# Transposes set one by one between matmuls in a routed gated feed-forward kernel

## The chip, the cores and the metric

The kernel runs on one core of a Trainium2 chip. The metric is the device time of one execution in microseconds; lower is better. Before the change it is 193.89 us (median of 3 runs, 193.79 to 194.16).

TensorE (PE) multiplies, VectorE (DVE), ScalarE (ACT) and GpSimd (POOL) do the rest, SyncE (SP) only starts transfers. Each engine has its own instruction queue, worked off in order, and the engines meet at semaphores, which this kernel sets and waits for by hand.

## What is computed

```python
x = x.reshape(2048, 512)                       # 4 x 512 tokens
n = layernorm(x)
for e in range(4):                             # token t belongs to one expert, by its token id
    W = ctx[e]                                 # 512 x 512; gate, up and down weight are the same array
    g = silu(n @ W.T);  u = n @ W.T
    y = (g * u) @ W.T
    out = where(expert == e, y, out)
x = x + out
bw = where(weight >= 0, 1, -1) * mean(|weight|, axis=1)
x = x + layernorm(x) @ bw.T + bias
```

## The kernel before

Tokens are sorted by expert into 16 tiles of 128 rows (`xs`). A tile at the border of two experts is worked on once for each of them, so there are 16 + 3 = 19 **items** (`NI`), each a pair of tile and expert read from small tables (`item_tile`, `item_expert`). Each 512 x 512 product is split into a high and a low fp32r part: `z` and `y` take 4 blocks of 3 matmuls (hi x hi, hi x lo, lo x hi), the last layer's `m` takes 4 blocks of 2. Every matmul is 128 x 128 against 512 columns.

The stages of an item i are:

- ACT `norm1(i)` (L345 to L349) writes the centred rows `h`; PE `transpose1(i)` (L703) turns `h` into the bank `ps_hT` with four 128 x 128 transposes; ACT copies it to `hT_hi`, and DVE `rest` (L559) makes `hT_lo = ps_hT - hT_hi`.
- PE `product1(i)` (L724) makes `z` in `ps_z`; ACT `make_silu` (L351), DVE `gate(i)` (L588) write the gated tile `gu`.
- PE `transpose_g(i)` (L732) turns `gu` into `ps_gT` with four transposes; ACT and DVE make `gT_hi` and `gT_lo` of it.
- PE `product2(i)` (L741) makes `y` in `ps_y`; DVE `residual(i)` (L563) adds it to the tile's rows.
- `LAG` = 5 items later the finished tile goes through the same steps for the last layer: `stats2`, `norm2`, `transpose2` into `ps_h2T`, `h2T_hi`, `h2T_lo`, `product3` into `ps_m`, `scale`, and on POOL the bias, the sum and the scatter to memory.

All orders are written out by hand in one `body(i)` per engine, for i = 0 to 17; item 18 and the last tiles have code of their own. PE's `body(i)` (L763) does z(i), the transposes of `h` for item i+1, the transposes of `h2` for tile i-5, y(i-1), the transposes of `gu` for item i, and m(i-5). There is no m before i = 5 and none at i = 17. For i = 5 and 6 (`late`) the transposes of `h2` stand in the middle of y. For i = 1 and 3 weight transposes stand ahead of y.

Two waits matter for what follows. `norm1(j)` overwrites the single buffer `h`, so it waits for the transposes of item j-1 (L348). And `residual(j)` overwrites rows of `xs` that the norm of a later item may still have to read, as a border tile belongs to several items, so it waits on `s_h` until norm1(j+3) is through:

```python
def residual(j, tile, ps=ps_y):
    dve.wait_ge(s_h, min(j + E, NI))      # E = 4: norm1(j + 3) has ended
    at_least(dve, s_x1, j)
    at_least(dve, s_y, j + 1)
```

Of the kernel before, what the change touches and what calls it, by code (L numbers as in the profile page):

```python
# [20 lines left out]
P = 128  # L21
# [19 lines left out]
def xattn_ffn(nc, x, token_ids, ctx_w, weight, bias, out):  # L41
# [4 lines left out]
    with ctx:  # L46
# [287 lines left out]
        @block.scalar  # L334
        def _(act):
            a = nc.scalar

            def prep_hi(w, blocks=range(KD)):
                for k in blocks:
                    n = prep_no[w, k]  # L340
                    act.wait_ge(s_prep_ps, n + 1)
                    at = (w * KD + k) * D
                    a.activation(ct_hi[:, at:at + D], prep_banks[n][:], ACT.Copy).then_inc(s_prep_hi, 1)

            def norm1(j):  # L345
                tile = load(act, item_tile, j, NT - 1)
                act.wait_ge(s_stats1, j + 1)
                at_least(act, s_hT_ps, j)  # L348
                a.activation(h[:], tile_of(xs, tile), ACT.Identity, bias=mv1[:, j, 0:1], scale=-1.0).then_inc(s_h, 1)  # L349

            def make_silu(i):  # L351
                if i == 0:
                    act.wait_ge(s_table, 1)
                act.wait_ge(s_rs1_in, i + 1)
                act.wait_ge(s_z, i + 1)
                a.activation(silu[:], ps_z[:], ACT.Silu, scale=rs1_in[:, i:i + 1]).then_inc(s_silu, 1)  # L356

            def make_gT_hi(i, hi):
                at_least(act, s_gT_ps, i + 1)
                a.activation(hi[:], ps_gT[:], ACT.Copy).then_inc(s_gT_hi, 1)  # L360

            def make_h2T_hi(j):
                at_least(act, s_h2T_ps, j + 1)
                at_least(act, s_m, j)
                a.activation(h2T_hi[:], ps_h2T[:], ACT.Copy).then_inc(s_h2T_hi, 1)

            def norm2(j):
                act.wait_ge(s_stats2, j + 1)
                at_least(act, s_h2T_ps, j)
                a.activation(h2[:], tile_of(xs, j), ACT.Identity, bias=mv2[:, j, 0:1], scale=-1.0).then_inc(s_h2, 1)  # L370

            def body(i):
                if has(i, NI):
                    make_silu(i)
                if has(i + 1, NI):
                    at_least(act, s_hT_ps, i + 2)
                    a.activation(hT_hi[:], ps_hT[:], ACT.Copy).then_inc(s_hT_hi, 1)
                if has(i - LAG, NT):
                    make_h2T_hi(i - LAG)
                if i in PREPS:  # L380
                    prep_hi(PREPS[i])
                if i == SIGNS:
                    for k in range(KD):
                        act.wait_ge(s_sign_ps, k + 1)
                        a.activation(half_sign[:, k], sign_banks[k][:].bitcast(f16)[:, 0:D], ACT.Copy)\
                         .then_inc(s_sign, 1)
                if has(i + 2, NI):
                    norm1(i + 2)
                if has(i, NI):
                    make_gT_hi(i, gT_hi)  # L390
                if has(i - LAG + 1, NT) and i != LAST_ITEM - 1:
                    norm2(i - LAG + 1)
                if i in (1, 2):

                    act.wait_ge(s_nat[WEIGHT], 16)
                    for b in (FIRST_HALF, SECOND_HALF)[i - 1]:

                        a.activation(silu[:], nat[:, WEIGHT, b], ACT.Abs, scale=2.0 / D,
                                     accum_out=row_abs[:, b:b + 1]).then_inc(s_row_abs, 1)
                        act.wait_ge(s_row_abs, b + 1)  # L400

            act.wait_ge(s_route, R["ones"])

            a.activation(silu[:, 0:1], ones[:, 0:1], ACT.Silu).then_inc(s_table, 1)

            act.wait_ge(s_iotas, 1)
            act.wait_ge(s_route, R["lane"])
            for c in range(ACT_CHUNKS):
                a.activation(lane_off[:, c], iota_lane[:], ACT.Abs, bias=lane[:, NC - ACT_CHUNKS + c:][:, 0:1],
                             scale=-1.0).then_inc(s_lane_off, 1)  # L410
            act.wait_ge(s_lane_off, ACT_CHUNKS)
            a.activation(lane_hot[:, NC - ACT_CHUNKS:], lane_off[:], ACT.Relu, bias=ones[:, 0:1],
                         scale=-1.0).then_inc(s_lane_hot, 1)
            prep_hi(0)
            prep_hi(1)
            act.wait_ge(s_item_tile, 1)
            norm1(0)
            act.wait_ge(s_hT_ps, 1)
            a.activation(hT_hi[:], ps_hT[:], ACT.Copy).then_inc(s_hT_hi, 1)
            norm1(1)  # L420
            for i in range(LAST_ITEM):
                body(i)
            make_silu(LAST_ITEM)
            norm2(LAST_TILE - 2)
            make_gT_hi(LAST_ITEM, hT_hi)
            make_h2T_hi(LAST_TILE - 2)
            norm2(LAST_TILE - 1)
            make_h2T_hi(LAST_TILE - 1)
            norm2(LAST_TILE)
            act.wait_ge(s_h2T_ps, NT)  # L430
            act.wait_ge(s_y, LAST_ITEM)
            a.activation(gT_hi[:], ps_h2T[:], ACT.Copy).then_inc(s_h2T_hi, 1)
# [3 lines left out]
        def _(dve):  # L436
# [164 lines left out]
            def body(i):  # L601
# [4 lines left out]
                    scale(i - LAG - 1)  # L606
                if has(i, NI):
                    gate(i)
                if has(i + 1, NI):
                    rest(hT_lo, ps_hT, hT_hi, s_hT_hi, s_hT_lo, i + 1)  # L610
                if has(i - LAG, NT):
                    rest(h2T_lo, ps_h2T, h2T_hi, s_h2T_hi, s_h2T_lo, i - LAG)
                if i in PREPS:
# [9 lines left out]
                    stats1(i + 3, next_tile)  # L623
                if has(i - 1, NI):
                    residual(i - 1, prev_tile)
                if has(i - LAG + 1, NT):
                    stats2(i - LAG + 1)
                if has(i, NI):
# [44 lines left out]
        def _(pe):  # L673
# [26 lines left out]
                for _ in range(times):  # L700
                    t.matmul(ps_prep[1][:], ct_hi[:, 0:P], ct_hi[:, 0:D], start=True, stop=True)  # L701

            def transpose1(j):  # L703
                at_least(pe, s_h, j + 1)
                at_least(pe, s_hT_lo, j)
                transpose(ps_hT, lambda b: h[:, b * P:(b + 1) * P]).then_inc(s_hT_ps, 1)

            def transpose2(j):
                at_least(pe, s_h2, j + 1)
                at_least(pe, s_h2T_lo, j)  # L710
                transpose(ps_h2T, lambda b: h2[:, b * P:(b + 1) * P]).then_inc(s_h2T_ps, 1)

            def product(ps, hi, lo, expert, blocks=range(KD)):

                for k in blocks:
                    blk = slice(k * P, (k + 1) * P)
# [2 lines left out]
                    t.matmul(ps[:], hi[:, blk], c_hi, start=(k == 0), stop=False)  # L719
                    t.matmul(ps[:], hi[:, blk], c_lo, start=False, stop=False)  # L720
                    last = t.matmul(ps[:], lo[:, blk], c_hi, start=False, stop=(k == KD - 1))  # L721
                return last

            def product1(i, expert):  # L724
                at_least(pe, s_hT_lo, i + 1)
                at_least(pe, s_gu, i)
                if i < E:

                    pe.wait_ge(s_prep_lo, prep_no[i, KD - 1] + 1)
                product(ps_z, hT_hi, hT_lo, expert).then_inc(s_z, 1)  # L730

            def transpose_g(i):  # L732
                at_least(pe, s_gu, i + 1)
                at_least(pe, s_gT_lo, i)
                transpose(ps_gT, lambda b: gu[:, b * P:(b + 1) * P]).then_inc(s_gT_ps, 1)

            def start_product2(j):
                at_least(pe, s_gT_lo, j + 1)
                at_least(pe, s_x1, j)

            def product2(j, expert):  # L741
                start_product2(j)
                product(ps_y, gT_hi, gT_lo, expert).then_inc(s_y, 1)

            def product3(ps, hi, lo, blocks=range(KD), cols=slice(0, D)):

                for k in blocks:
                    blk = slice(k * P, (k + 1) * P)
                    sign = half_sign[:, k, cols]
                    t.matmul(ps[:, cols], hi[:, blk], sign, start=(k == 0), stop=False)  # L750
                    last = t.matmul(ps[:, cols], lo[:, blk], sign, start=False, stop=(k == KD - 1))  # L751
                return last

            def start_product3(j):
                if j == 0:
# [7 lines left out]
            def body(i):  # L763
# [3 lines left out]
                if has(i, NI):  # L767
                    product1(i, e_now)
                late = i in (LAG, LAG + 1)
                if has(i + 1, NI):  # L770
                    transpose1(i + 1)
                if has(i - LAG, NT) and not late:
                    transpose2(i - LAG)
                if i in PREPS:
# [7 lines left out]
                if late:  # L782

                    start_product2(i - 1)
                    product(ps_y, gT_hi, gT_lo, e_prev, FIRST_HALF)
                    transpose2(i - LAG)
                    product(ps_y, gT_hi, gT_lo, e_prev, SECOND_HALF).then_inc(s_y, 1)
                elif has(i - 1, NI):
                    product2(i - 1, e_prev)
                if has(i, NI):  # L790
                    transpose_g(i)
                if has(i - LAG, NT) and i != LAST_ITEM - 1:
                    start_product3(i - LAG)
                    product3(ps_m, h2T_hi, h2T_lo).then_inc(s_m, 1)

            pe.wait_ge(s_ident, 1)
            prep(0, range(1))
# [17 lines left out]
            e_17, e_18 = (load(pe, item_expert, j, E - 1) for j in (LAST_ITEM - 1, LAST_ITEM))  # L815
            product1(LAST_ITEM, e_18)
            start_product3(LAST_TILE - 3)
            product3(ps_m, h2T_hi, h2T_lo).then_inc(s_m, 1)
            transpose_g(LAST_ITEM)
            transpose2(LAST_TILE - 2)  # L820
            product2(LAST_ITEM - 1, e_17)
            pe.wait_ge(s_gT_lo, NI)
            product(ps_hT, hT_hi, hT_lo, e_18).then_inc(s_y, 1)
            start_product3(LAST_TILE - 2)
            product3(ps_m, h2T_hi, h2T_lo).then_inc(s_m, 1)
            transpose2(LAST_TILE - 1)
            start_product3(LAST_TILE - 1)
            product3(ps_m, h2T_hi, h2T_lo, range(1))
            transpose2(LAST_TILE)
            product3(ps_m, h2T_hi, h2T_lo, range(1, KD)).then_inc(s_m, 1)  # L830
            pe.wait_ge(s_h2T_lo, NT)
            for ps, cols in zip((ps_z, ps_gT), COL_HALVES):
                product3(ps, gT_hi, gT_lo, cols=cols).then_inc(s_m, 1)

# [15 lines left out]
```

## Time and profile before

| | |
|---|---|
| median of 3 runs | 193.89 us (193.79 to 194.16) |
| the profiled execution: its own time, its span | 193.76 us, 192.0 us |
| TensorE busy, weight loads busy | 92% and 76% of the span |
| VectorE, ScalarE, GpSimd busy | 64%, 43%, 54% |
| TensorE's share of the chain of work that ended last | 87% |
| DMA | 14.37 MB, 75 GB/s on average |

The page's slices show TensorE at nine tenths or more from about 19 us to 178 us, with the granted clock at full speed throughout. No other engine is near that. Loading of weights and rows lies in the first 35 us.

In the rows of a timeline, a line gives start, length, engine, source line, operation, output and inputs, and, in brackets, how long the engine had been idle before and who ended it. A matmul's recorded length reaches past the start of the next one, since matmuls are pipelined; the distance of two starts is what one costs.

### The profile page before, as it was taken

The numbers are of one execution on the slowest core, as the hardware profiler recorded it, in microseconds if no ns is written. First come the engines' busy times: TensorE is split into PE (matmuls) and PEld (weight loads), VectorE is DVE, ScalarE is ACT, GpSimd is POOL, SyncE is SP. The second block draws the span as 40 slices with busy tenths as digits, with TensorE's granted clock in tenths as the row PEclk, the third lists the DMA queues.
The fourth block names the chain that finished last, engine by engine and source line by source line (L and its number), as shares of the span: only waits on it lengthen the run. The fifth ranks groups of instructions, "written<-read, shape, count | busy, mean of one in ns | idle before, by whom it ended". The sixth has DMA issues, their size and how long they took to land.

```text
span 192.0 us, 3314 instructions
## 1 busy us (share of the span) xinstructions
PE 175.7 (92%) x923; PEld 145.1 (76%) x923; DVE 123.1 (64%) x257; ACT 82.4 (43%) x144; POOL 104.5 (54%) x168
## 2 busy tenths in 40 slices
PE   1589999999999999999999999999999999999740
PEld 0577988888888888888888888888888888888430
DVE  3987889565567485574848475655749474556860
ACT  3683576475445344252444434242534443141300
POOL 3668587622061937557383938466573837172630
PEclk9999999999999999999999999999999999999997
DMA  4759995520020010110101010110101010001021
GB/s 138 301 134 324 398 361 164 161 54 0 9 49 0 2 55 6 52 55 0 58 0 55 2 58 2 55 55 3 55 0 55 0 58 24 31 3 56 24 85 55
DMA packets 6176, 14.37 MB, mean 75 GB/s; under 512 B 1296, under 2 KB 1296, under 8 KB 6160
## 3 DMA queue, kind: packets, MB, share of 16 engines
q0 software_dynamic: 2560, 8.39, 12.6%
q1 hardware_dynamic: 3600, 5.78, 8.8%
q8 instruction: 9, 0.15, 0.3%
q14 instruction: 7, 0.06, 0.1%
HBM read 9.97 MB, written 4.20 MB: 74 GB/s over the span
## 4 chain that ended last, share of the span: by engine, by line
PE 87%; DVE 5%; DMA 3%; issue 1%; POOL 0%; ACT 0%; DVEq 0%
PE ps_z L719 9%; PE ps_z L720 9%; PE ps_z L721 9%; PE ps_y L719 9%; PE ps_y L720 9%; PE ps_y L721 9%; PE ps_m L750 7%; PE ps_m L751 7%; PE ps_gT L687 4%; PE ps_hT L687 4%; PE ps_h2T L687 4%; PE ps_prep L701 2%; DMA xs<-in_x,token_of 2%; PE ps_prep L687 1%; DMA tid<-in_token_ids 1%
## 5 line engine op out<-in xcount | busy, mean ns | idle before, releaser
L255 POOL TENSOR_SCALAR var<-mv 128x1 f32<-128x1 f32 x35 | 7.9, 225 | 60.2 <-DVE mv L576 51.8
L592 DVE SCALAR_TENSOR_TENSOR gu<-ps_z,rs_in,silu 128x512 f32<-128x512 f32 x19 | 14.3, 751 | 35.3 <-ACT silu L356 35.3
L356 ACT ACTIVATE silu<-ps_z,rs_in 128x512 f32<-128x512 f32 x19 | 13.1, 687 | 40.9 <-PE ps_z L721 40.0
L719 PE MATMUL ps_z<-ct_hi,hT_hi 128*128 x76 | 30.6, 403 | 0.0
L719 PE MATMUL ps_y<-ct_hi,gT_hi 128*128 x72 | 30.2, 419 | 0.0
L720 PE MATMUL ps_z<-ct_lo,hT_hi 128*128 x76 | 30.2, 397 | 0.0
L721 PE MATMUL ps_z<-ct_hi,hT_lo 128*128 x76 | 29.9, 393 | 0.0
L721 PE MATMUL ps_y<-ct_hi,gT_lo 128*128 x72 | 28.5, 395 | 0.0
L720 PE MATMUL ps_y<-ct_lo,gT_hi 128*128 x72 | 28.5, 395 | 0.0
L750 PE MATMUL ps_m<-half_sign,h2T_hi 128*128 128x512 f32 x60 | 24.9, 414 | 1.4 <-DVE h2T_lo L561 1.4
L751 PE MATMUL ps_m<-half_sign,h2T_lo 128*128 128x512 f32 x60 | 23.7, 395 | 0.0
L360 ACT ACTIVATE gT_hi<-ps_gT 128x512 fp32r<-128x512 f32 x18 | 10.8, 600 | 26.8 <-PE ps_gT L687 26.8
L257 POOL TENSOR_TENSOR rs<-var,minus_half 128x1 f32<-128x1 f32 x35 | 19.9, 568 | 2.9
L247 POOL DMA_INDIRECT xs<-in_x,token_of x16 | 16.3, 1017 | 5.1 <-issue 3.9
L275 POOL TENSOR_TENSOR xs<-xs,bias_bc 128x512 f32<-128x512 f32 x14 | 18.0, 1286 | 1.9 <-ACT h L370 1.9
L370 ACT ACTIVATE h<-xs,mv 128x512 f32<-128x512 f32 x16 | 11.6, 724 | 16.2 <-DVE mv L576 16.2
L569 DVE TENSOR_TENSOR xs<-ps_y,xs 128x512 f32 x18 | 12.4, 692 | 9.1 <-PE ps_y L721 9.0
L284 POOL TENSOR_TENSOR out_rows<-xs,scaled 128x512 f32<-128x512 f32 x14 | 18.0, 1286 | 0.0
L289 POOL DMA_INDIRECT out_rows_dram<-out_rows,token_of x14 | 15.7, 1121 | 4.0 <-POOL out_rows L284 4.0
L719 PEld LDWEIGHTS ps_z<-ct_hi,hT_hi 128*128 128x128 f32 x76 | 14.3, 188 | 3.6 <-issue 0.3
L721 PEld LDWEIGHTS ps_z<-ct_hi,hT_lo 128*128 128x128 f32 x76 | 14.3, 188 | 3.4
L720 PEld LDWEIGHTS ps_z<-ct_lo,hT_hi 128*128 128x128 f32 x76 | 14.3, 188 | 3.1
(161 smaller groups left out, 338.7 us busy)
## 6 DMA issues: line engine op xcount, KB each, us to landing
nat<-in_ctx_w SPq DMA_DIRECT2D x4, 1024.0 KB, 7.1
nat<-in_weight SPq DMA_DIRECT2D x1, 1024.0 KB, 12.8
xs<-in_x,token_of POOLq DMA_INDIRECT x16, 3.9
bias_bc<-in_bias SPq DMA_DIRECT2D x1, 256.0 KB, 12.4
alpha<-alpha_dram SPq DMA_DIRECT2D x1, 256.0 KB, 3.4
out_rows_dram<-out_rows,token_of POOLq DMA_INDIRECT x14, 2.9
tid<-in_token_ids SPq DMA_DIRECT2D x1, 8.0 KB, 1.6
alpha_dram<-row_abs SPq DMA_DIRECT2D x1, 2.0 KB, 10.9
```

The source lines that it names most:

```text
L247: pool.indirect_dma_start(out=xs[:, j * D:(j + 1) * D], out_offset=None, in_=x, in_offset=bass.IndirectOffsetOnAxis(ap=token_of[:, j:j + 1 ...
L257: g.tensor_tensor(rs[:, j:j + 1], var[:, j:j + 1], minus_half[:], ALU.pow).then_inc(s_rs, 1)
L275: g.tensor_tensor(tile_of(xs, j), tile_of(xs, j), bias_bc[:], ALU.add).then_inc(s_xb, 1)
L284: g.tensor_tensor(out_rows[half][:], tile_of(xs, j), scaled[:], ALU.add).then_inc(s_out, 1)
L289: pool.indirect_dma_start(out=out, out_offset=bass.IndirectOffsetOnAxis(ap=places, axis=0), in_=rows[:], in_offset=None).then_inc(s_scatte ...
L592: v.scalar_tensor_tensor(gu[:], ps_z[:], rs1_in[:, i:i + 1], silu[:], ALU.mult, ALU.mult)\
L687: last = t.transpose(ps[:, b * P:(b + 1) * P], src(b), identity[:])
L719: t.matmul(ps[:], hi[:, blk], c_hi, start=(k == 0), stop=False)
L720: t.matmul(ps[:], hi[:, blk], c_lo, start=False, stop=False)
L721: last = t.matmul(ps[:], lo[:, blk], c_hi, start=False, stop=(k == KD - 1))
L750: t.matmul(ps[:, cols], hi[:, blk], sign, start=(k == 0), stop=False)
L751: last = t.matmul(ps[:, cols], lo[:, blk], sign, start=False, stop=(k == KD - 1))
```

## The change

PE: the four transposes of `h` for item i+1 leave their place between z(i) and y(i-1). One now stands behind each of the four blocks of y(i-1), also in the two late items. The four transposes of `gu` for item i leave their place between y(i-1) and m(i-5); one stands behind each block of m(i-5). Where there is no m, they stay a group of four behind y. The transposes of `h` for item 1, at i = 0, stay where they were. The number of matmuls and transposes is the same, and every transpose that waits for something does so at the first of its four, as before.

ACT: the copy to `hT_hi` moves from ahead of `make_h2T_hi` and of the weight copies to just ahead of `norm1(i+2)`. DVE: the making of `hT_lo(i+1)` moves from behind `gate(i)` to behind `residual(i-1)`. POOL and SP are not touched.

```diff
 ACT body(i)
                     make_silu(i)
-                if has(i + 1, NI):
-                    at_least(act, s_hT_ps, i + 2)
+                if i == 0:
+                    act.wait_ge(s_hT_ps, 2)
                     a.activation(hT_hi[:], ps_hT[:], ACT.Copy).then_inc(s_hT_hi, 1)
...
+                if i > 0 and has(i + 1, NI):
+                    act.wait_ge(s_hT_ps, i + 2)
+                    a.activation(hT_hi[:], ps_hT[:], ACT.Copy).then_inc(s_hT_hi, 1)
                 if has(i + 2, NI):
                     norm1(i + 2)
 DVE body(i)
                     gate(i)
-                if has(i + 1, NI):
-                    rest(hT_lo, ps_hT, hT_hi, s_hT_hi, s_hT_lo, i + 1)
+                if i == 0:
+                    rest(hT_lo, ps_hT, hT_hi, s_hT_hi, s_hT_lo, 1)
...
                     residual(i - 1, prev_tile)
+                if i > 0 and has(i + 1, NI):
+                    rest(hT_lo, ps_hT, hT_hi, s_hT_hi, s_hT_lo, i + 1)
 PE
-            def product(ps, hi, lo, expert, blocks=range(KD)):
+            def product(ps, hi, lo, expert, blocks=range(KD), next_item=None):
...
                     last = t.matmul(ps[:], lo[:, blk], c_hi, start=False, stop=(k == KD - 1))
-                return last
+                    if k == KD - 1:
+                        last.then_inc(s_z if ps is ps_z else s_y, 1)
+                    if next_item is not None:
+                        transpose1(next_item, (k,))
...
                     last = t.matmul(ps[:, cols], lo[:, blk], sign, start=False, stop=(k == KD - 1))
-                return last
+                    if k == KD - 1:
+                        last.then_inc(s_m, 1)
+                    if gate_of is not None:
+                        transpose_g(gate_of, (k,))
 PE body(i)
-                if has(i + 1, NI):
-                    transpose1(i + 1)
+                if i == 0:
+                    transpose1(1)
...
-                    product2(i - 1, e_prev)
-                if has(i, NI):
-                    transpose_g(i)
+                    product2(i - 1, e_prev, next_item=i + 1)
                 if has(i - LAG, NT) and i != LAST_ITEM - 1:
                     start_product3(i - LAG)
-                    product3(ps_m, h2T_hi, h2T_lo).then_inc(s_m, 1)
+                    product3(ps_m, h2T_hi, h2T_lo, gate_of=i)
+                else:
+                    transpose_g(i)
```

`transpose1` and `transpose_g` take the blocks they are to do; the waits stand at block 0, the signal at block 3.

On PE, at the end of a y product with an m product behind it, before (the last matmul of y, the transposes of `gu`, the first matmuls of m):

```order
L721 MATMUL ps_y<-ct_hi,gT_lo 128x512
L687 MATMUL ps_gT<-ident,gu 128x128 [waits s_gT_lo,s_gu]
L687 MATMUL ps_gT<-ident,gu 128x128 x3
L750 MATMUL ps_m<-half_sign,h2T_hi 128x512 [waits s_scaled,s_h2T_lo]
L751 MATMUL ps_m<-half_sign,h2T_lo 128x512
L750 MATMUL ps_m<-half_sign,h2T_hi 128x512
```

and now, from the last block of y on:

```order
L728 MATMUL ps_y<-ct_hi,gT_hi 128x512
L729 REGISTER_ALU
L729 MATMUL ps_y<-ct_lo,gT_hi 128x512
L730 MATMUL ps_y<-ct_hi,gT_lo 128x512
L713 MATMUL ps_hT<-ident,h 128x128
L766 MATMUL ps_m<-half_sign,h2T_hi 128x512 [waits s_scaled,s_h2T_lo]
L767 MATMUL ps_m<-half_sign,h2T_lo 128x512
L749 MATMUL ps_gT<-ident,gu 128x128 [waits s_gT_lo,s_gu]
L766 MATMUL ps_m<-half_sign,h2T_hi 128x512
L767 MATMUL ps_m<-half_sign,h2T_lo 128x512
L749 MATMUL ps_gT<-ident,gu 128x128
```

The last transpose of `h` for item i+1 comes right behind the last matmul of y(i-1); in the code before it had come ahead of the whole of y(i-1).

On ACT, in one body with a tile in the last layer (`h` at L349 is norm1, `h` at L370 is norm2), before:

```order
L356 ACTIVATE silu<-ps_z,rs_in 128x512 [waits s_z,s_rs1_in]
L377 ACTIVATE hT_hi<-ps_hT 128x512 [waits s_hT_ps]
L365 ACTIVATE h2T_hi<-ps_h2T 128x512 [waits s_m,s_h2T_ps]
L202 TENSOR_LOAD item_tile
L202 ISA x2
L349 ISA [waits s_hT_ps,s_stats1]
L349 ACTIVATE h<-xs,mv 128x512
L360 ACTIVATE gT_hi<-ps_gT 128x512 [waits s_gT_ps]
```

and now:

```order
L356 ACTIVATE silu<-ps_z,rs_in 128x512 [waits s_z,s_rs1_in]
L365 ACTIVATE h2T_hi<-ps_h2T 128x512 [waits s_m,s_h2T_ps]
L389 ACTIVATE hT_hi<-ps_hT 128x512 [waits s_hT_ps]
L202 TENSOR_LOAD item_tile
L202 ISA x2
L349 ISA [waits s_hT_ps,s_stats1]
L349 ACTIVATE h<-xs,mv 128x512
L360 ACTIVATE gT_hi<-ps_gT 128x512 [waits s_gT_ps]
```

The copy `hT_hi` and `h2T_hi` have changed places; norm1 (L349) stood and stands behind both.

On DVE, in the same body, before (the ISA row at L569 holds the waits of the residual):

```order
L592 SCALAR_TENSOR_TENSOR gu<-ps_z,rs_in,silu 128x512 [waits s_gT_ps,s_silu]
L561 TENSOR_TENSOR hT_lo<-ps_hT,hT_hi 128x512 [waits s_hT_hi]
L561 TENSOR_TENSOR h2T_lo<-ps_h2T,h2T_hi 128x512 [waits s_h2T_hi]
L555 ISA [waits s_rows9]
L555 BN_STATS bn<-xs 128x6
L557 BN_AGGR mv<-bn 128x2 [waits s_bn1]
L569 ISA [waits s_y,s_x1,s_h]
L569 TENSOR_TENSOR xs<-ps_y,xs 128x512
L574 BN_STATS bn<-xs 128x6 [waits s_x1]
```

and now:

```order
L595 SCALAR_TENSOR_TENSOR gu<-ps_z,rs_in,silu 128x512 [waits s_gT_ps,s_silu]
L564 TENSOR_TENSOR h2T_lo<-ps_h2T,h2T_hi 128x512 [waits s_h2T_hi]
L558 ISA [waits s_rows9]
L558 BN_STATS bn<-xs 128x6
L560 BN_AGGR mv<-bn 128x2 [waits s_bn1]
L572 ISA [waits s_y,s_x1,s_h]
L572 TENSOR_TENSOR xs<-ps_y,xs 128x512
L564 TENSOR_TENSOR hT_lo<-ps_hT,hT_hi 128x512 [waits s_hT_hi]
L577 BN_STATS bn<-xs 128x6 [waits s_x1]
```

`hT_lo` went from the place behind the gate to the place behind the residual and its waits.

## Rows read from the trace of the kernel before

**Rows 1.** Busy time by stretch, one steady item: PE, PEld, DVE, ACT, POOL, granted clock

```profile
105.05:113.83 8.78, 8.78 (x45) 7.23 (x44) 5.61 (x11) 3.70 (x7) 5.36 (x9) 1.00 0.08 31
```

**Rows 2.** Waits of PE: total us, times, longest

```profile
PE ps_prep L687 <- DMA nat<-in_ctx_w: 2.8, 1, 2.8
PE ps_m L750 <- DVE h2T_lo L561: 1.4, 1, 1.4
```

**Rows 3.** Timeline of PE, a steady item, from y over gT and m to z

```profile
102.51 0.39 PE L721 MATMUL ps_y<-ct_hi,gT_lo 128*128 x1
102.74 0.60 PE L687 MATMUL ps_gT<-ident,gu 128*128 128x128 f32 x4
103.10 0.48 PE L750 MATMUL ps_m<-half_sign,h2T_hi 128*128 128x512 f32 x1
103.42 0.40 PE L751 MATMUL ps_m<-half_sign,h2T_lo 128*128 128x512 f32 x1
...
105.05 0.39 PE L719 MATMUL ps_z<-ct_hi,hT_hi 128*128 x1
```

**Rows 4.** Timeline of PE, the same item, from z over hT and h2T to y

```profile
107.61 0.39 PE L721 MATMUL ps_z<-ct_hi,hT_lo 128*128 x1
107.84 0.60 PE L687 MATMUL ps_hT<-ident,h 128*128 128x128 f32 x4
108.28 0.60 PE L687 MATMUL ps_h2T<-ident,h 128*128 128x128 f32 x4
...
108.96 0.40 PE L720 MATMUL ps_y<-ct_lo,gT_hi 128*128 x1
```

**Rows 5.** Timeline of PE: two matmuls of 256 columns near the end

```profile
183.47 0.28 PE L751 MATMUL ps_gT<-half_sign,gT_lo 128*128 128x256 f32 x1
183.59 0.28 PE L750 MATMUL ps_gT<-half_sign,gT_hi 128*128 128x256 f32 x1
```

**Rows 6.** Timeline of DVE and ACT in the steady item

```profile
103.16 0.69 DVE L569 TENSOR_TENSOR xs<-ps_y,xs 128x512 f32 x1 [0.35 <-PE ps_y L721]
...
108.69 0.59 ACT L377 ACTIVATE hT_hi<-ps_hT 128x512 fp32r<-128x512 f32 x1
...
109.50 0.68 DVE L561 TENSOR_TENSOR hT_lo<-ps_hT,hT_hi 128x512 fp32r<-128x512 f32 x1
...
109.91 0.72 ACT L349 ACTIVATE h<-xs,mv 128x512 f32 x1
```

**Rows 7.** Timeline: PE transposes item 0, then ACT, DVE and z(0)

```profile
16.17 0.60 PE L687 MATMUL ps_hT<-ident,h 128*128 128x128 f32 x4
...
16.81 0.60 ACT L419 ACTIVATE hT_hi<-ps_hT 128x512 fp32r<-128x512 f32 x1 [1.88 <-PE ps_hT L687]
...
17.43 0.69 DVE L561 TENSOR_TENSOR hT_lo<-ps_hT,hT_hi 128x512 fp32r<-128x512 f32 x1 [1.33 <-ACT hT_hi L419]
17.51 0.73 ACT L349 ACTIVATE h<-xs,mv 128x512 f32 x1
...
18.27 0.49 PE L719 MATMUL ps_z<-ct_hi,hT_hi 128*128 x1
...
18.60 0.40 PE L720 MATMUL ps_z<-ct_lo,hT_hi 128*128 x1
```

**Rows 8.** Timeline of DVE and ACT in items 1 and 2

```profile
32.48 0.69 DVE L569 TENSOR_TENSOR xs<-ps_y,xs 128x512 f32 x1
...
33.09 0.68 DVE L561 TENSOR_TENSOR gT_lo<-ps_gT,gT_hi 128x512 fp32r<-128x512 f32 x1
...
35.68 0.59 ACT L377 ACTIVATE hT_hi<-ps_hT 128x512 fp32r<-128x512 f32 x1
...
36.16 0.73 ACT L349 ACTIVATE h<-xs,mv 128x512 f32 x1
```

**Rows 9.** Timeline of PE in item 2, where no m product follows

```profile
38.04 0.60 PE L687 MATMUL ps_gT<-ident,gu 128*128 128x128 f32 x4
38.40 0.48 PE L719 MATMUL ps_z<-ct_hi,hT_hi 128*128 x1
```

More of the change, by code:

```diff
@@ L701, in warm, with transpose1 @@
                     t.matmul(ps_prep[1][:], ct_hi[:, 0:P], ct_hi[:, 0:D], start=True, stop=True)
[L703 to L706, printed above, removed]
+            def transpose1(j, blocks=range(KD)):
+                for b in blocks:
+                    if b == 0:
+                        at_least(pe, s_h, j + 1)
+                        at_least(pe, s_hT_lo, j)
+                    last = t.transpose(ps_hT[:, b * P:(b + 1) * P], h[:, b * P:(b + 1) * P], ident[:])
+                    if b == KD - 1:
+                        last.then_inc(s_hT_ps, 1)
             def transpose2(j):
@@ L729, in product1, with transpose_g @@
                     pe.wait_ge(s_prep_lo, prep_no[i, KD - 1] + 1)
[L730 to L735, printed above, removed]
+                product(ps_z, hT_hi, hT_lo, expert)
+            def transpose_g(i, blocks=range(KD)):
+                for b in blocks:
+                    if b == 0:
+                        at_least(pe, s_gu, i + 1)
+                        at_least(pe, s_gT_lo, i)
+                    last = t.transpose(ps_gT[:, b * P:(b + 1) * P], gu[:, b * P:(b + 1) * P], ident[:])
+                    if b == KD - 1:
+                        last.then_inc(s_gT_ps, 1)
             def start_product2(j):
@@ L739, in start_product2, with product2, product3 @@
                 at_least(pe, s_x1, j)
-            def product2(j, expert):
+            def product2(j, expert, next_item=None):
                 start_product2(j)
-                product(ps_y, gT_hi, gT_lo, expert).then_inc(s_y, 1)
-            def product3(ps, hi, lo, blocks=range(KD), cols=slice(0, D)):
+                product(ps_y, gT_hi, gT_lo, expert, next_item=next_item)
+            def product3(ps, hi, lo, blocks=range(KD), cols=slice(0, D), gate_of=None):
                 for k in blocks:
@@ L784, in body @@
                     start_product2(i - 1)
-                    product(ps_y, gT_hi, gT_lo, e_prev, FIRST_HALF)
+                    product(ps_y, gT_hi, gT_lo, e_prev, FIRST_HALF, next_item=i + 1)
                     transpose2(i - LAG)
-                    product(ps_y, gT_hi, gT_lo, e_prev, SECOND_HALF).then_inc(s_y, 1)
+                    product(ps_y, gT_hi, gT_lo, e_prev, SECOND_HALF, next_item=i + 1)
                 elif has(i - 1, NI):
-                    product2(i - 1, e_prev)
-                if has(i, NI):
-                    transpose_g(i)
+                    product2(i - 1, e_prev, next_item=i + 1)
                 if has(i - LAG, NT) and i != LAST_ITEM - 1:
                     start_product3(i - LAG)
-                    product3(ps_m, h2T_hi, h2T_lo).then_inc(s_m, 1)
+                    product3(ps_m, h2T_hi, h2T_lo, gate_of=i)
+                else:
+                    transpose_g(i)
             pe.wait_ge(s_ident, 1)
@@ L817, in _ @@
             start_product3(LAST_TILE - 3)
-            product3(ps_m, h2T_hi, h2T_lo).then_inc(s_m, 1)
+            product3(ps_m, h2T_hi, h2T_lo)
             transpose_g(LAST_ITEM)
@@ L822, in _ @@
             pe.wait_ge(s_gT_lo, NI)
-            product(ps_hT, hT_hi, hT_lo, e_18).then_inc(s_y, 1)
+            product(ps_hT, hT_hi, hT_lo, e_18)
             start_product3(LAST_TILE - 2)
-            product3(ps_m, h2T_hi, h2T_lo).then_inc(s_m, 1)
+            product3(ps_m, h2T_hi, h2T_lo)
             transpose2(LAST_TILE - 1)
@@ L829, in _ @@
             transpose2(LAST_TILE)
-            product3(ps_m, h2T_hi, h2T_lo, range(1, KD)).then_inc(s_m, 1)
+            product3(ps_m, h2T_hi, h2T_lo, range(1, KD))
             pe.wait_ge(s_h2T_lo, NT)
             for ps, cols in zip((ps_z, ps_gT), COL_HALVES):
-                product3(ps, gT_hi, gT_lo, cols=cols).then_inc(s_m, 1)
+                product3(ps, gT_hi, gT_lo, cols=cols)
 def kernel(x, itok_BxS_13_99985, ctx_2048, L0_ffn_weight, L0_ffn_bias):
```

## Prediction

> **What bounds the kernel now.** I read the busy times by stretch first. In a steady item of 8.78 us PE is busy for all 8.78 us at the full granted clock, DVE for 5.61, POOL for 5.36 and ACT for 3.70 [rows 1]. The list of PE's waits says the same of the whole run: behind the start there is one wait worth naming, 1.4 us near the end [rows 2]. So PE's own work sets the time, and anything that makes PE wait comes on top in full.
>
> Next, what the work costs, from distances of starts in the timeline. From 103.42 to 105.05 are 7 matmuls, from 105.05 to 107.61 are 11: 0.233 us each [rows 3, 4]. An item has 12 + 12 + 8 = 32 of them, 7.46 us; the rest of 8.78 us, 1.32 us, is its 12 transposes: 0.11 us each. The groups agree. From 102.51 to 103.42 lie two matmuls and 4 transposes, 0.91 - 0.47 = 0.44 us; from 107.61 to 108.96 two matmuls and 8 transposes, 1.35 - 0.47 = 0.88 us [rows 3, 4]. Twice the transposes cost twice as much, so nothing is paid for entering or leaving a group.
>
> **What the change removes.** Nothing. It moves 8 of 12 transposes per item out of groups. As a group has no fixed cost, a single one should cost 0.11 us as well. What bounds this? From below, 128 columns as the matmuls stream them: 256 columns cost 0.12 us [rows 5], half of the 512-column matmul's 0.233, so 128 would cost 0.06. From above, one whole recorded weight load left uncovered behind each single transpose: 7.23 us in 44 loads, 0.16 us [rows 1]. I take 0.11, the value of the same operation in a group, and keep 0.06 and 0.16 for the range.
>
> **What the change adds: a path that had slack loses it.** Follow hT of item i+1. Before, its transposes stood ahead of y(i-1): hT_hi at 108.69, hT_lo at 109.50 to 110.18, and z(i+1) began near 113.83 (one period of 8.78 after 105.05), so there were 3.6 us of slack [rows 3, 6]. Now the last of the four stands behind the last matmul of y. Call its start t. What must happen before z(i+1) streams, link by link:
>
> 1. The transpose ends at t + 0.27: a group of four lasts 0.60, the last starts 3 x 0.11 into it [rows 3].
> 2. ACT starts hT_hi 0.04 later: group 16.17 + 0.60 = 16.77, copy at 16.81 [rows 7]. t + 0.31.
> 3. norm1(i+2) is the next on ACT. It starts 0.70 behind the copy where the copy had been waited for (16.81, 17.51), since the tile number is loaded in between [rows 7]; 0.48 where the queue was full (35.68, 36.16) [rows 8]. ACT will now wait at every item, so 0.70. It lasts 0.73. End: t + 1.74.
> 4. Now the link that the diff doesn't show. `residual(i-1)` waits on `s_h` for (i-1)+4, which is norm1(i+2). Before, that norm had run during y (109.91 to 110.63), and the residual waited for y alone: 102.51 + 0.39 = 102.90, start 103.16, so 0.26 from release to start [rows 3, 6]. Now norm1(i+2) ends last. Residual: t + 2.00.
> 5. hT_lo(i+1) is queued behind the residual on DVE: 0.61 from start to start, as from the residual at 32.48 to gT_lo at 33.09 [rows 8], then 0.68 [rows 6]. End: t + 3.29.
> 6. z: in item 0 hT_lo ended at 17.43 + 0.69 = 18.12, and the first matmul streamed one pitch ahead of the second, 18.60 - 0.23 = 18.37 [rows 7]. So 0.25. z streams at t + 3.54.
>
> What covers this on PE? Three kinds of item:
>
> - i = 5 to 16 (12 items): behind t come the transpose 0.11, m with 8 x 0.233 = 1.87, and 4 transposes of gu 0.44, so z could stream at t + 2.42. PE waits 3.54 - 2.42 = 1.12 us. 12 x 1.12 = 13.4 us.
> - i = 1 to 4 (4 items): no m. Behind t come 0.11 + 0.44 = 0.55 (z follows the group of gT directly, 38.04 and 38.40 [rows 9]). PE waits 2.99 us. 4 x 2.99 = 12.0 us. Before, y stood between and covered it.
> - i = 17: no m, but no norm1 either, since there is no item 19. The residual starts on y alone, 0.42 after the slot where t now is (102.74 to 103.16 [rows 3, 6]); hT_lo at t + 1.03, its end t + 1.71, z at t + 1.96. PE waits 1.96 - 0.55 = 1.41 us.
>
> Sum: 13.4 + 12.0 + 1.4 = 26.8 us. Nothing later in the item swallows it: the other chains (z, silu, gate, gT; residual, stats2, norm2, h2T) start from z or from the residual. The latest of these, gT_lo(i), now ends about 1.6 us behind hT_lo, while z (2.8 us) covers it; m waits for h2T_lo, which DVE makes earlier now that hT_lo is out of its way. No queue but ACT's and DVE's is passed by a moved step: behind the waiting residual on DVE stand hT_lo, stats2 and gT_lo; behind the waiting hT_hi on ACT stand norm1, gT_hi and norm2; POOL gets its statistics later, with 3.4 us of 8.78 free [rows 1].
>
> The profiled execution is 193.76 us. 193.76 + 26.8 = 220.6; the median of the runs lies 0.13 above it: **220.7 us**.
>
> **The rivals.**
>
> *The chain without norm1.* If norm1(i+2) were not what the residual waits for last, hT_lo would start at t + 1.03 for all items and z could stream at t + 1.96. With m in between (2.42) nothing waits; the five items without m wait 1.41 each: 7.1 us, 201.0 us. Against it stands the wait itself, on the DVE row of the residual. For it: nothing but a misread count.
>
> *The clock falls.* Four pauses of PE of nearly 3 us come in the first items. The granted clock stood at 1.00 in every stretch I read between 0 and 185 us, across waits of 2.8 and 1.4 us [rows 2], though these were single. If after each of the four long pauses one z product (2.8 us) ran at 1.2 instead of 2.4 GHz, it would cost 4 x 2.8 = 11 us more: 232 us. The Trainium skill (TensorE: Matmul & The Clock Gate, "What's actually happening") says that throttled is the default and activity releases it, which is the rule by which this would happen.
>
> *Faster: single transposes get their weight load for nothing.* If a transpose between two long matmuls cost only its stream, 0.06 us, then with 12 items of 8 single transposes and 5 of 4, so 116 of them, 116 x 0.05 = 5.8 us would go: 188 us. It ends there only if the path above stays covered in all items; with the path as computed, only the three transposes ahead of t in each y count, 17 x 3 x 0.05 = 2.6 us, and it gives 218. The deciding point: z must be ready by t + 0.55 without m, and the two shortest links alone, ACT's copy of 0.59 and DVE's 0.68, are longer. The Trainium skill (same page, "Step-by-step: what each phase is for") has the queue pull the next tile's weights in under the running matmul, which would speak for this; its figure for a warm stream of 128 columns, 55.6 ns, gives the same 0.06 as an estimate.
>
> *Nothing changes.* Should hT's path be covered after all and a transpose cost 0.11, the time stays 193.9. It needs the same as above.
>
> **How the numbers follow.** Forecast as computed 0.84, the chain without norm1 0.05, the clock 0.07, faster 0.02, nothing 0.02. Within the forecast, links 3 and 4 have shorter values: 0.48 for 0.70, and release to start as quick as the 0.04 of link 2 for 0.26. If both held in 16 items it would be 16 x 0.44 = 7.0 us less, 213.7. A transpose of 0.06 takes another 2.6 off; one of 0.16 adds 17 x 3 x 0.05 = 2.6 us, and 0.1 us more on the chain adds 1.7. That spans 211 to 225. The low corner needs all of it together and the clock lies above, so I give 213 to 226. A measurement of this kernel tells 0.2%, 0.4 us, from no change. Faster 0.02, same 0.02, slower 0.96.
>
> **What would show it.** In the profile after: PE's waits have a row of ps_z for DVE hT_lo, 17 times, some 27 us in total, the longest near 3 us in items 2 to 5; steady items last 9.9 us instead of 8.78; the residual is released by ACT's h, not by ps_y; the distance from a y matmul over one transpose to the next y matmul is 0.233 + 0.11 = 0.34 us. I am wrong if the residual is still released by ps_y, if z(i+1) follows m without a gap, or if the distance over one transpose is far from 0.34.

## The result and the profile after

The changed kernel takes 221.85 us (median of 4 runs, 221.17 to 222.22), against 193.84 us of the kernel before (193.74 to 194.16): a ratio of 1.144, 95% interval 1.141 to 1.147. It is 28.0 us slower. The forecast was 220.7 us, 26.8 us slower, range 213 to 226.

The list of waits of the whole kernel, the rows that matter (engine and line, who it waited for, us in total, times, longest):

```profile
ACT hT_hi L389 <- PE ps_hT L713: 37.7, 17, 2.5
...
DVE xs L572 <- ACT h L349: 34.7, 16, 3.4
PEld ps_z L728 <- issue: 26.2, 18, 2.8
PE ps_z L728 <- DVE hT_lo L564: 20.5, 17, 2.6
...
DVE xs L572 <- PE ps_y L730: 3.2, 2, 1.6
...
PE ps_m L766 <- DVE h2T_lo L564: 1.4, 1, 1.4
```

PE had no wait behind the start but the 1.4 us near the end [rows 2]. Now it waits at 17 z products for hT_lo, and the residual (`xs`, L572) is released by ACT's `h` in 16 of its items. The page's line on the chain says the same: PE's share of it fell from 87% to 65%, DVE and ACT have 13% and 8%.

One steady item of the changed kernel, from its timeline; t is the transpose at 112.59:

```profile
112.35 0.40 PE L730 MATMUL ps_y<-ct_hi,gT_lo 128*128 x1
112.59 0.27 PE L713 MATMUL ps_hT<-ident,h 128*128 128x128 f32 x1
112.61 0.48 PE L766 MATMUL ps_m<-half_sign,h2T_hi 128*128 128x512 f32 x1
112.89 0.60 ACT L389 ACTIVATE hT_hi<-ps_hT 128x512 fp32r<-128x512 f32 x1 [2.46 <-PE ps_hT L713]
...
113.59 0.73 ACT L349 ACTIVATE h<-xs,mv 128x512 f32 x1
...
114.47 0.69 DVE L572 TENSOR_TENSOR xs<-ps_y,xs 128x512 f32 x1 [2.32 <-ACT h L349]
...
114.89 0.27 PE L749 MATMUL ps_gT<-ident,gu 128*128 128x128 f32 x1
115.08 0.68 DVE L564 TENSOR_TENSOR hT_lo<-ps_hT,hT_hi 128x512 fp32r<-128x512 f32 x1
...
115.90 0.49 PE L728 MATMUL ps_z<-ct_hi,hT_hi 128*128 x1 [0.73 <-DVE hT_lo L564]
116.23 0.39 PE L729 MATMUL ps_z<-ct_lo,hT_hi 128*128 x1
```

Read against [rows 3, 4, 6]: norm1 (L349), which used to run during y, starts 1.00 us behind t; the residual follows it, hT_lo follows the residual, z follows hT_lo. z streams one pitch ahead of its second matmul, 116.23 - 0.23 = 116.00, so 3.41 us behind t; PE's last transpose before it was through at about 115.00. The distance t to z is 3.40 to 3.44 us in 14 of the 16 items with norm1 (3.68 in item 3, where the clock was low, and 3.71 in item 12, both below); the period of steady items is 9.79 us (z records at 106.11 and 115.90) against 8.78 [rows 1], so PE waits 3.41 - 2.42 = 0.99 us in each, with 2.42 us of work behind t as forecast.

Something else stands in the first items. The timeline of PE at the end of item 1, which has no m product:

```profile
31.68 0.27 PE L713 MATMUL ps_hT<-ident,h 128*128 128x128 f32 x1
31.79 0.60 PE L749 MATMUL ps_gT<-ident,gu 128*128 128x128 f32 x4
...
34.99 0.50 PE L728 MATMUL ps_z<-ct_hi,hT_hi 128*128 x1 [2.60 <-DVE hT_lo L564]
...
35.32 0.60 PE L729 MATMUL ps_z<-ct_lo,hT_hi 128*128 x1
...
35.72 0.63 PE L730 MATMUL ps_z<-ct_hi,hT_lo 128*128 x1
36.14 0.63 PE L728 MATMUL ps_z<-ct_hi,hT_hi 128*128 x1
36.57 0.63 PE L729 MATMUL ps_z<-ct_lo,hT_hi 128*128 x1
...
38.28 0.62 PE L730 MATMUL ps_z<-ct_hi,hT_lo 128*128 x1
38.70 0.42 PE L728 MATMUL ps_z<-ct_hi,hT_hi 128*128 x1
```

and busy times by stretch (PE, PEld, DVE, ACT, POOL, then the granted clock):

```profile
31.00:35.00 4.00, 1.40 (x11) 0.99 (x9) 2.49 (x6) 2.88 (x6) 3.23 (x5) 1.00 0.67 200
35.00:39.00 4.00, 4.00 (x11) 3.15 (x12) 0.44 (x1) 0.26 (x2) 2.23 (x3) 0.57 0.49 145
...
45.90:49.50 3.60, 3.60 (x10) 2.85 (x11) 0.45 (x1) 0.26 (x2) 0.00 (x0) 0.57 0.14 5
...
57.00:61.00 4.00, 3.39 (x15) 2.76 (x16) 1.06 (x2) 0.23 (x1) 0.00 (x0) 1.00 0.18 66
```

After the first pause matmuls are 0.43 us apart instead of 0.233, which is 1.2 instead of 2.4 GHz; the granted clock of the stretch is 0.57. The same follows the second pause (45.9), not the third and fourth. From the second to the twelfth matmul of z took 3.88 us in the one and 3.48 us in the other against 2.33 in all others, and in the item of 45.90 the second began 0.26 late: 1.55 + (1.15 + 0.26) = 3.0 us in all. The waits of this text are the profile's; the time in which PE streams nothing is 0.26 us longer (worked out below), so behind the first pause 2.86 us.

### The profile page after: what moved, and what is told of

The parts are those of the page before. It is cut to its first block, busy times and chain, and to the rows that moved or that the text cites. A ratio compares the mean times of both kernels' runs of the same rounds, so it can differ in the third digit from the quotient of the medians.

```text
span 220.5 us, 3314 instructions
## 1 busy us (share of the span) xinstructions
PE 183.2 (83%) x923; PEld 143.0 (65%) x923; DVE 121.7 (55%) x257; ACT 85.1 (39%) x144; POOL 104.5 (47%) x168
## 4 chain that ended last, share of the span: by engine, by line
PE 65%; DVE 13%; ACT 8%; issue 4%; DMA 4%; ACTq 2%; DVEq 1%; POOL 0%; SPq 0%
PE ps_z L728 11%; PE ps_z L729 8%; PE ps_z L730 8%; PE ps_y L728 7%; PE ps_y L729 7%; PE ps_y L730 7%; DVE xs L572 5%; ACT h L349 5%; DVE hT_lo L564 5%; PE ps_h2T L692 4%; PE ps_hT L713 4%; DMA nat<-in_ctx_w 3%; ACT hT_hi L389 2%; PE ps_prep L706 2%; DMA xs<-in_x,token_of 2%
## 5 line engine op out<-in xcount | busy, mean ns | idle before, releaser
L728 PE MATMUL ps_z<-ct_hi,hT_hi 128*128 x76 | 33.2, 436 | 20.5 <-DVE hT_lo L564 20.5
L728 PEld LDWEIGHTS ps_z<-ct_hi,hT_hi 128*128 128x128 f32 x76 | 15.1, 199 | 29.1 <-issue 26.2
L728 PE MATMUL ps_y<-ct_hi,gT_hi 128*128 x72 | 34.0, 472 | 0.0
L572 DVE TENSOR_TENSOR xs<-ps_y,xs 128x512 f32 x18 | 12.5, 692 | 37.8 <-ACT h L349 34.7
L729 PE MATMUL ps_z<-ct_lo,hT_hi 128*128 x76 | 31.2, 411 | 0.0
L730 PE MATMUL ps_z<-ct_hi,hT_lo 128*128 x76 | 31.1, 410 | 0.0
L766 PE MATMUL ps_m<-half_sign,h2T_hi 128*128 128x512 f32 x60 | 28.0, 466 | 1.4 <-DVE h2T_lo L564 1.4
L389 ACT ACTIVATE hT_hi<-ps_hT 128x512 fp32r<-128x512 f32 x17 | 10.2, 597 | 37.7 <-PE ps_hT L713 37.7
L713 PE MATMUL ps_hT<-ident,h 128*128 128x128 f32 x76 | 19.6, 271 | 0.0
L370 ACT ACTIVATE h<-xs,mv 128x512 f32<-128x512 f32 x16 | 11.6, 725 | 15.7 <-DVE mv L579 15.7
L730 PEld LDWEIGHTS ps_z<-ct_hi,hT_lo 128*128 128x128 f32 x76 | 15.0, 197 | 3.7
```

The lines of the kernel that those rows point to most:

```text
L572: v.tensor_tensor(tile_of(xs, tile), ps[:], tile_of(xs, tile), ALU.add).then_inc(s_x1, 1)
L713: last = t.transpose(ps_hT[:, b * P:(b + 1) * P], h[:, b * P:(b + 1) * P], ident[:])
```

## The experiments

All of them do the whole computation; the last adds matmuls that nobody reads. The distances from t to z are read from the timelines as above.

**1. norm1 off the path: two buffers for h.**

```diff
+        hs = (h, h_b)
 norm1(j)
-                at_least(act, s_hT_ps, j)
-                a.activation(h[:], ...
+                at_least(act, s_hT_ps, j - 1)
+                a.activation(hs[j % 2][:], ...
 ACT body(i), i > 0
+                norm1(i + 2)
                 act.wait_ge(s_hT_ps, i + 2)
                 a.activation(hT_hi[:], ps_hT[:], ACT.Copy).then_inc(s_hT_hi, 1)
-                norm1(i + 2)
```

> The changed kernel, with two buffers for h in turn, so that norm1(i+2) may run ahead of the copy hT_hi(i+1) and does, on ACT, during y. All arithmetic is done. Theory (the residual waits for norm1, and hT_lo stands behind the residual): the residual is released by y again, 0.42 us behind the last transpose's start t; hT_lo starts at t + 1.03, ends at t + 1.71, z streams at t + 1.95. The 12 items with an m product (cover 2.42) wait no more, the five without (cover 0.55) wait 1.4 us each: 193.8 + 7.0 + 0.3 for single transposes = 201.2 us. Rival (it is enough that the copy and hT_lo come late, norm1 is beside the path): no change, 221.8. Rival (hT_lo's place behind a residual that is released by y costs more than the row distances say): 203 to 206.

203.09 us (202.38 to 204.06), ratio 1.046 (1.043 to 1.050). In items with m the wait is gone: z records at 96.08, 104.89, 113.69, a period of 8.81 us. Its waits of PE:

```profile
PE ps_z L729 <- DVE hT_lo L565: 6.5, 5, 2.0
```

Four of the five items without m have z 1.94 us behind t, as computed (1.95), and a wait of 1.14. The fifth waited 1.98 us, because there DVE was late by itself: the residual stands behind the sign masks and stats1 of item 2.

```profile
38.53 1.42 DVE L622 TENSOR_SCALAR sign<-nat 128x512 f16<-128x512 f32 x4
...
40.72 0.18 DVE L561 BATCH_NORM_AGGREGATE mv<-bn 128x2 f32<-128x6 f32 x1
40.94 0.69 DVE L573 TENSOR_TENSOR xs<-ps_y,xs 128x512 f32 x1
41.55 0.68 DVE L565 TENSOR_TENSOR hT_lo<-ps_hT,hT_hi 128x512 fp32r<-128x512 f32 x1
```

This 0.85 us and one stretch of slow matmuls behind that pause (1.5 us; granted clock 0.66 from 42 to 47 us), with a first z that starts 0.3 later than in the kernel before (18.59 against 18.27), are most of what the 201.2 us of the expectation lacked against the profiled execution, 204.06. The four executions agree: two took 202.4 us at a mean granted clock of 0.992 and 0.993, two 203.7 and 204.1 at 0.978. The rival that had norm1 beside the path expected 221.8; it falls. Taking norm1 off the path saves 18.8 us, of which some 1.5 to 3 are the clock that fell less often. The run takes away two ties at once that held norm1 to the last transpose, the single buffer `h` and the place behind the copy on ACT; whether either alone would have held it was not run.

**2. hT_lo ahead of the residual on DVE.**

```diff
 DVE body(i), i > 0
+                rest(hT_lo, ps_hT, hT_hi, s_hT_hi, s_hT_lo, i + 1)
                 residual(i - 1, prev_tile)
-                rest(hT_lo, ps_hT, hT_hi, s_hT_hi, s_hT_lo, i + 1)
```

> The changed kernel, with hT_lo(i+1) ahead of residual(i-1) on DVE; norm1 stays behind the copy on ACT and the residual still waits for it. Theory: the wait for norm1 costs only through the queue, so hT_lo starts 0.03 behind the copy at t + 0.93, ends at t + 1.61, z at t + 1.85; five items wait 1.3 us each: 193.8 + 6.5 + 0.3 = 200.6 us. Residual, stats2, norm2 and gT_lo are later than before by up to 2 us and stay under z. Rival (the norm1 wait hurts by another way too, through the late residual, stats2 or gT_lo): steady items stay longer than 8.8 us, 205 to 222.

200.99 us (200.62 to 201.03), ratio 1.036 (1.034 to 1.038). The forecast was 200.6. Five waits of 1.1 us are left, and z is 1.87 us behind t:

```profile
PE ps_z L728 <- DVE hT_lo L564: 5.3, 5, 1.1
```

The residual still waits for norm1 here, in the steady item too, and it costs nothing:

```profile
101.48 0.69 DVE L572 TENSOR_TENSOR xs<-ps_y,xs 128x512 f32 x1 [0.25 <-ACT h L349]
...
101.94 0.48 PE L728 MATMUL ps_z<-ct_hi,hT_hi 128*128 x1
```

z begins while the residual is under way. Runs 1 and 2 cut the same chain at two places, and each takes away 19 to 21 us, up to 3 of them the clock's: the loss in steady items needed both the wait and the queue behind it.

**3. The last transpose of h one block earlier.**

```diff
                     if next_item is not None:
-                        transpose1(next_item, (k,))
+                        transpose1(next_item, {0: (0,), 1: (1,), 2: (2, 3), 3: ()}[k])
```

> The changed kernel, with the fourth transpose of h behind block 2 of y (right behind the third) instead of behind block 3. Theory (a chain of fixed length 3.42 us hangs from the last transpose): t comes 3 matmuls, 0.70 us, earlier against the end of y, so PE's pause is 0.70 shorter in all 17 items, steady period 9.79 - 0.70 = 9.09: 221.8 - 11.9 = 209.9 us; if the pauses in the first items, then 1.9 us, no longer bring the clock down, 3.0 less: 206.9. Rival (the chain hangs from the end of y, by s_y, and not from the last transpose): 221.8.

212.59 us (211.18 to 212.84), ratio 1.094 (1.090 to 1.099). The period is 9.08 us (z records at 92.91, 102.00, 111.07), 0.71 less, as expected from a chain that hangs from the last transpose: hT_hi starts at 99.00, behind transposes at 98.58, while y goes on to 99.27.

```profile
98.58 0.38 PE L713 MATMUL ps_hT<-ident,h 128*128 128x128 f32 x2
...
99.00 0.60 ACT L389 ACTIVATE hT_hi<-ps_hT 128x512 fp32r<-128x512 f32 x1 [1.74 <-PE ps_hT L713]
```

The number was missed by 2.7 us from the higher of the two expected. Item 17 gained nothing, since its residual is released by y (0.7 us of it). The clock came down three times in the first items instead of not at all or twice, behind pauses of 1.9 us: the granted clock was 0.79, 0.88, 0.66 and 0.66 in the stretches from 42 to 46, 46 to 53, 53 to 58 and 64 to 69 us. Counted from z to z against the changed kernel's distances less 0.70, these stretches cost some 4.7 us, against 3.0 there. With the 0.7 of item 17 that accounts for it: 209.9 + 0.7 + 1.7 = 212.3. That pauses of 1.9 us would keep the clock up was wrong.

**4. Only the transposes of h spread, gu's in a group ahead of m.**

```diff
 PE body(i)
+                transpose_g(i)
                 if has(i - LAG, NT) and i != LAST_ITEM - 1:
                     start_product3(i - LAG)
-                    product3(ps_m, h2T_hi, h2T_lo, gate_of=i)
-                else:
-                    transpose_g(i)
+                    product3(ps_m, h2T_hi, h2T_lo)
```

> Half of the change: only the transposes of h are spread over y; those of gu are the group of four behind y, ahead of m, as before. Theory: what is between t and z on PE is the same sum (m 1.87 + 4 transposes 0.44), the chain from t too, so the whole loss remains: 221.8, or 0.2 less for single transposes of 0.114 instead of 0.110. Rival (the spread of gu in m is part of the loss, as it delays gT_hi on ACT and gT_lo): several us less than 221.8.

223.06 us (220.94 to 223.65), ratio 1.147 (1.141 to 1.153), the same as the whole change within the intervals. t to z is 3.41 to 3.43 us in the items with m (3.71 in item 12), the period 9.79. The profiled run is 1.4 us longer than that of the changed kernel (spans 221.9 and 220.5), and it has three z products at the lower clock instead of two.

**5. Only the transposes of gu spread over m; h's where they were.** The edits of the change to `transpose1`, to ACT and to DVE are taken back:

```diff
 PE body(i)
-                if i == 0:
-                    transpose1(1)
+                if has(i + 1, NI):
+                    transpose1(i + 1)
...
-                    product2(i - 1, e_prev, next_item=i + 1)
+                    product2(i - 1, e_prev)
```

> The other half of the change: the transposes of gu are spread over m in the 12 items that have one, those of h stand as a group between z and y as before, with ACT and DVE in the order of before. Theory (the loss comes from h's path alone; a single transpose costs 0.114 against 0.110 in a group): 193.9 + 48 x 0.004 = 194.1 us, within 0.2% of before. gT_hi and gT_lo come 1.9 us later and stay under z. Rivals: a single transpose costs its stream alone, 0.06: 193.9 - 2.4 = 191.5; a single transpose leaves a weight load uncovered, 0.16: 196.3.

194.32 us (11 runs, 194.16 to 194.46), ratio 1.0024 (1.0015 to 1.0033). Steady items take 8.77 us (z records at 96.95 and 105.72) against 8.78 [rows 1], so a single transpose costs here what one in a group does:

```profile
104.32 0.39 PE L762 MATMUL ps_m<-half_sign,h2T_lo 128*128 128x512 f32 x1
104.55 0.27 PE L744 MATMUL ps_gT<-ident,gu 128*128 128x128 f32 x1
104.57 0.48 PE L761 MATMUL ps_m<-half_sign,h2T_hi 128*128 128x512 f32 x1
104.89 0.39 PE L762 MATMUL ps_m<-half_sign,h2T_lo 128*128 128x512 f32 x1
```

From 104.32 to 104.89 are two matmuls and a transpose: 0.57 - 0.47 = 0.10 to 0.11 us. The 0.5 us are in items 5 and 6, by 0.3 each (z(6) and z(7) come 0.3 and 0.6 later than before, counted from the first z; behind them the gap grows no more and shrinks by 0.1). There the four gu transposes used to stand between y and m and covered the end of h2T_lo's path; now m waits:

```profile
58.36 0.69 DVE L561 TENSOR_TENSOR h2T_lo<-ps_h2T,h2T_hi 128x512 fp32r<-128x512 f32 x1 [0.77 <-ACT h2T_hi L365]
...
58.70 0.40 PE L725 MATMUL ps_y<-ct_hi,gT_lo 128*128 x1
...
59.20 0.47 PE L761 MATMUL ps_m<-half_sign,h2T_hi 128*128 128x512 f32 x1
```

m would have followed y at 58.93. The expectation had not seen this wait, and the prices of 0.06 and 0.16 for a single transpose fall.

**6. The spread where it is covered.** Both spreads in items 5 to 16, hT_lo ahead of the residual there; items 1 to 4 and 17 as before:

```diff
+def SPREAD(i):
+    return LAG <= i < LAST_ITEM - 1
 ACT, DVE, PE body(i)
-                if i == 0:
+                if not SPREAD(i) and has(i + 1, NI):
...
-                if i > 0 and has(i + 1, NI):
+                if SPREAD(i) and has(i + 1, NI):
 PE body(i)
-                    product2(i - 1, e_prev, next_item=i + 1)
+                    product2(i - 1, e_prev, next_item=i + 1 if SPREAD(i) else None)
```

> The whole spread, h and gu, but only in the 12 items with an m product, and there with hT_lo ahead of the residual on DVE; items 1 to 4 and 17 are as before. Theory (the spread itself costs next to nothing; chain 1.87 from the last transpose against a cover of 2.42): no pause at any z, 193.9 + 96 x 0.004 = 194.3 us. Rival (the late norm1 and residual cost something in steady items): period above 8.83, over 195.5. Rival (single transposes are cheaper than grouped ones where nothing waits): below 193.5.

194.28 us (11 runs, 194.15 to 194.60), ratio 1.0022 (1.0013 to 1.0031). No z waits, 96 of the 116 single transposes are there, and the time is 0.46 us above before: under 0.005 us for each. The steady period is 8.81 us:

```profile
96.53 0.48 PE L732 MATMUL ps_z<-ct_hi,hT_hi 128*128 x1
...
105.35 0.48 PE L732 MATMUL ps_z<-ct_hi,hT_hi 128*128 x1
```

Some 0.3 of the 0.46 is once more in items 5 and 6: z(8) comes 0.3 later than before, counted from the first z, and m starts 0.38 behind the last matmul of y there (58.52 to 58.90), with one transpose between, where the changed kernel has 0.26 (112.35 to 112.61). Nothing is won by placing them singly, and the loss of the change is not in the spreading.

**7. The pauses of the first items filled.** Behind the four gu transposes of items 1 to 4:

```diff
+                if 0 < i < LAG:
+                    (wait until the last reader of the bank is done)
+                    for _ in range(9):
+                        t.matmul(ps_prep[1][:], ct_hi[:, 0:P], ct_hi[:, 0:D], start=True, stop=True)
```

> The changed kernel with 9 matmuls of 512 columns into a bank not used at that time, behind the four gu transposes of items 1 to 4, whose result nobody reads; they take 2.1 us of the 2.9 us in which PE does nothing there and end before hT_lo does. Theory (the two stretches of 0.43 us matmuls behind the first pauses are the clock coming down after PE did little, 3.0 us in all): the granted clock stays 1.00 there, all matmuls 0.233, 221.8 - 3.0 = 218.8 us. Rival (they are slow for another reason, such as the weight and bias transfers of that time, 400 GB/s until 32 us): 221.8 as before.

219.24 us (219.08 to 219.81), ratio 1.131 (1.130 to 1.133): 2.6 us less than the changed kernel, by doing more. t to z is 3.41 to 3.43 us as without the filling (3.71 in item 12), and from the second to the twelfth matmul every z takes 2.32 to 2.36 us. The same stretch as above:

```profile
32.20 2.33 PE L821 MATMUL ps_prep<-ct_hi 128*128 128x512 f32 x9
35.04 0.49 PE L729 MATMUL ps_z<-ct_hi,hT_hi 128*128 x1 [0.52 <-DVE hT_lo L565]
35.38 0.39 PE L730 MATMUL ps_z<-ct_lo,hT_hi 128*128 x1
35.61 0.40 PE L731 MATMUL ps_z<-ct_hi,hT_lo 128*128 x1
```

```profile
35.00:39.00 4.00, 3.96 (x18) 3.20 (x19) 0.55 (x2) 1.00 (x3) 2.23 (x3) 1.00 0.52 143
```

The transfers of that time are the same (143 GB/s here, 145 there), so they are not what slowed the matmuls. The second slow stretch of the changed kernel had next to none, 5 GB/s in its row. It was the clock, and it came down because PE had paused.

No version tried beats the kernel before. PE is busy all through a steady item, and a moved transpose costs there what it cost before, so moving them has nothing to remove and can add waits.

## Why the prediction was right

**What bounds the kernel, and the price of a single transpose.** Both held. A single transpose measured 0.10 to 0.12 us (run 5 and run 6 from periods and from neighbouring starts) against the 0.11 taken from groups; that a group has no fixed cost was the reading that decided it. The Trainium skill's load time of 107 ns for 128 columns (TensorE: Matmul & The Clock Gate, section "LDWEIGHTS (loading the stationary operand)") agrees with these distances.

**The chain.** It ran in the order written, with these distances: 0.30 to hT_hi (0.31 predicted), 0.70 to norm1 (0.70), 0.73 for norm1, then the residual, 0.61 to hT_lo (0.61), its 0.68, and 0.24 to z (0.25). One link was mis-sized. I took 0.26 from the release to the start of the residual, from a row where y had released it; behind norm1 it is 114.47 - 114.32 = 0.15. So 3.41 in place of 3.54, and over 16 items 2.0 us too much.

**The wait that the diff does not show.** Runs 1 and 2 show it by cutting it: 19 to 21 us go with norm1 off the path and with hT_lo off the queue behind the residual, the clock's part included. Run 3 shows that the chain hangs from the last transpose, run 4 that h's half of the change has the whole loss. Item 17, with no norm1, came out as computed: z 1.94 us behind t, predicted 1.96.

**The rivals.** The chain without norm1 (201.0) is what runs 1 and 2 make of the kernel, and not what it does. The faster case is ruled out by runs 5 and 6. The clock is where the forecast was incomplete: I set it apart as a case of its own at 0.07, with every pause bringing it down at 2.8 us each. It came down behind two of four, at about 1.5 us each. The step that failed is that the forecast's own sum held nothing for it, where 3.0 us were lost. The reason given against it was that the granted clock stood at 1.00 across a wait of 2.8 us at the start [rows 2]. The same trace says otherwise of the work behind that wait: groups of four transposes follow each other every 0.85 us until about 11.8 us and every 0.44 from then on, though the granted clock of both stretches is given as 1.00.

```profile
9.25 1.06 PE L687 MATMUL ps_z<-ident,nat 128*128 128x128 f32 x4
...
12.26 0.60 PE L687 MATMUL ps_h2T<-ident,nat 128*128 128x128 f32 x4
```

So PE worked at half the pace there. That this was the clock is not shown, but the wait of 2.8 us was no evidence that it stays up.

**The sum.** 26.8 predicted, less 2.0 for the residual's start, plus 3.0 for the clock, plus 0.3 for one item (12) where norm1 came 0.3 late on ACT, with no other engine as its releaser (copy at 132.50, norm1 at 133.49), plus 0.2 us that the first z starts later in this execution (18.49 against 18.27 [rows 7]) gives 28.3; the spans differ by 28.5. The 0.3 was to be seen before the change: there the same norm1, the one of [rows 6], starts 1.22 us behind its copy and those of the neighbouring items 0.95. That the total lay only 1.2 us off is partly luck: the two larger errors have opposite signs.

**What the profile was to show.** The 17 waits of ps_z, the residual released by ACT's `h` and the distance over one transpose (0.34 us predicted for one matmul and a transpose; from 112.35 to 112.93 are two matmuls and a transpose, 0.58, so 0.58 - 0.23 = 0.35) were as announced; the steady period was 9.79 and not 9.9. The waits add up to 20.5 us and not 27: their rows count from the recorded end of the last transpose, which reaches 0.16 us past its slot, to a record that begins 0.10 before the streaming. With 0.26 x 17 = 4.4 us put back it is 24.9, against 26.8 - 2.0 + 0.3 = 25.1.

## What to carry to other kernels

When an operation moves later, follow its result through every queue it will stand in, and read the waits of each instruction ahead of it there. A wait that had long been satisfied (here the residual's, for a norm three items on) may come to hang from the very operation that was moved, and then two instructions that share no data (here the residual and hT_lo) form a chain. Count cover by kind of item: the four items without m but with norm1 lost 2.9 us each, the one without either 1.4, the others 1.0. And before spreading small matmuls among large ones, compare a group of four with one of eight in the trace: if the second costs twice the first, as here, a group has no fixed cost that spreading could save.

## What was unexpected

PE's clock came down behind pauses of 1.9 to 2.6 us in items where PE otherwise worked, to 0.43 us per matmul for some six to eight matmuls, in some items and not in others: twice in the changed kernel, three times in runs 3 and 4, once in run 1 (behind its pause of 1.98), never in run 2, whose five pauses were 1.1 us, and never in run 7, where they were filled. In the kernel before, PE waited 1.4 us near the end, with the matmuls behind at full pace. Which pause brings it down was not settled; it also makes the times of these kernels scatter more (run 4: 2.7 us between lowest and highest, at mean granted clocks of 0.981 and 0.968, against 0.4 in run 2). The Trainium skill (TensorE: Matmul & The Clock Gate, section "What's actually happening") says that the clock gate follows how busy PE has been recently, which agrees with run 7.

ACT loads a tile number between hT_hi and norm1. Where the copy had been waited for, norm1 starts 0.70 us behind it, where the queue was full, 0.48 [rows 7, 8]; in the changed kernel it is 0.70 in all items but one. The difference, 0.22 us each time, would be the load that could not run ahead of the waiting copy; no run takes it out to show that.
